# A gated feed-forward stage rewritten as one unrolled pipeline of 32 chunks

**Trace summary.** One profiled execution on the slowest core, in us unless ns is written; L12 is line 12 of the kernel. 1 busy time (PEld: TensorE's weight loads), 2 busy tenths in 40 slices (PEclk: granted clock), 3 DMA queues, 4 the chain that ended last, 5 costly groups with the idle time before them and its releaser, 6 DMA issues. The chain is left out here.

```text
span 4860.8 us, 73741 instructions
## 1 busy us (share of the span) xinstructions
PE 3983.4 (82%) x26062; PEld 3397.9 (70%) x26062; DVE 2617.9 (54%) x5856; ACT 1399.8 (29%) x4217; POOL 1254.5 (26%) x1748
## 2 busy tenths in 40 slices
PE   7999999993665999999579999977676859998685
PEld 5778878783543888888268888866554548887354
DVE  6777677774655555544735455456254344444632
ACT  2333333332333222222422222224211224443132
POOL 1111111101231333333023333333204720000075
PEclk9999999996877999999789999988888979999798
DMA  1000000000001000000010000010045930000497
GB/s 57 10 9 9 9 10 9 6 1 26 26 10 44 16 30 30 30 30 30 15 40 31 30 30 30 30 41 1 9 126 158 221 93 1 1 1 23 130 244 175
DMA packets 148533, 221.78 MB, mean 46 GB/s; under 512 B 25978, under 2 KB 102458, under 8 KB 147531
## 3 DMA queue, kind: packets, MB, share of 16 engines
q1 hardware_dynamic: 123434, 177.86, 11.4%
q0 software_dynamic: 24864, 40.91, 4.5%
HBM read 182.22 MB, written 36.50 MB: 45 GB/s over the span
## 5 line engine op out<-in xcount | busy, mean ns | idle before, releaser
L1557 PE MATMUL ssm_pBC<-ssm_x_inner_high,ssm_w_bc_high 128*128 128x256 f32 x2304 | 704.8, 306 | 37.6 <-POOL ssm_w_bc_low L1503 37.6
L1557 PE MATMUL ssm_pBC<-ssm_x_inner_high,ssm_w_bc_low 128*128 128x256 f32 x2304 | 645.1, 280 | 0.0
L1557 PE MATMUL ssm_pBC<-ssm_x_inner_low,ssm_w_bc_high 128*128 128x256 f32 x2304 | 645.0, 280 | 0.0
L1557 PEld LDWEIGHTS ssm_pBC<-ssm_x_inner_high,ssm_w_bc_high 128*128 128x128 f32 x2304 | 435.2, 189 | 51.5 <-issue 37.8
L1557 PEld LDWEIGHTS ssm_pBC<-ssm_x_inner_low,ssm_w_bc_high 128*128 128x128 f32 x2304 | 436.4, 189 | 2.4
L1557 PEld LDWEIGHTS ssm_pBC<-ssm_x_inner_high,ssm_w_bc_low 128*128 128x128 f32 x2304 | 434.2, 188 | 0.0
L1511 POOL TENSOR_TENSOR ssm_inv<-ssm_ssq_bounded,ssm_minus_half 128x8 f32<-128x8 f32 x96 | 158.1, 1647 | 760.8 <-DVE ssm_ssq_bounded L1728 760.6
L830 POOL TENSOR_TENSOR attn_a_oss_eps<-attn_a_oss,attn_a_eps_o 128x4 f32<-128x4 f32 x64 | 12.7, 199 | 945.3 <-ACT attn_a_sqo L752 945.3
L1503 POOL TENSOR_TENSOR ssm_w_bc_low<-ssm_w_bc,ssm_w_bc_high 128x1024 fp32r<-128x1024 f32 x78 | 186.4, 2391 | 186.5 <-ACT ssm_w_bc_high L1674 186.5
L1691 ACT ACTIVATE ssm_zth<-ssm_zt 128x256 f32<-128x256 f32 x96 | 40.0, 417 | 648.5 <-DVE ssm_zt L1765 648.5
L2327 POOL DMA_INDIRECT x_rows<-moe_exp_out,moe_token_of_slot x128 | 203.1, 1586 | 72.4 <-issue 34.7
(11 more groups left out here) (519 smaller groups left out, 11703.8 us busy)
## 6 DMA issues: line engine op xcount, KB each, us to landing
moe_w<-in_w13T SPq DMA_DIRECT2D x128, 352.0 KB, 4.2
ssm_w_bc<-in_xw_bc SPq DMA_DIRECT2D x78, 512.0 KB, 5.0
moe_w<-in_w2T SPq DMA_DIRECT2D x128, 192.0 KB, 5.0
attn_a_w_stage<-in_w_qkvg SPq DMA_DIRECT2D x56, 128.0 KB, 2.2
xn_rows<-moe_first_xn SPq DMA_DIRECT2D x2, 2560.0 KB, 9.6
x_rows<-moe_route_zero_rows SPq DMA_DIRECT2D x2, 2176.0 KB, 8.9
x_rows<-all_x SPq DMA_DIRECT2D x2, 2048.0 KB, 8.9
all_x<-x_rows SPq DMA_DIRECT2D x8, 512.0 KB, 7.0
```

What stands on the lines that cost most here:

```text
L1557: last = mm(pBC[q][:, h, :], ws[w_part][:, k, h, :], xm[x_part][:, k, ds((m % HB) * SEQ, SEQ)], start=(k + h + w_part + x_part == 0), stop ...
```

**Old kernel.**

| what | us |
|---|---|
| time, median of 3 runs (lowest to highest) | 4869.32 (4866.17 to 4872.04) |
| profiled execution: its time / its span | 4862.51 / 4860.8 |
| TensorE busy over the whole span | 3983.4 |
| VectorE busy over the whole span | 2617.9 |
| first feed-forward layer: first gate matmul starts | at 1251.5 |
| first feed-forward layer: last addition to x starts, and its length | at 1388.73, 0.48 |
| first feed-forward layer: silu product / h, each of 32, mean | 0.683 / 0.687 |
| second feed-forward layer: last gate matmul starts | at 3390.8 |

**Reference program.**

```python
def _L0_ffn_ref(x, w_gate_up, w_proj):
    ...
    wq_gu = ternary_quant(w_gate_up)
    gu = jnp.einsum('bsd,hd->bsh', x, wq_gu)
    gate, up = jnp.split(gu, 2, axis=-1)
    h = jax.nn.silu(gate) * up
    hn = rms_norm(h)
    wq_p = ternary_quant(w_proj)
    return jnp.einsum('bsh,dh->bsd', hn, wq_p)
...
x = x + _L0_ffn_ref(_layernorm(x, axis=-1), L0_ffn_w_gate_up, L0_ffn_w_proj)
```

**Patch.** The rounds become a written-out sequence of 32 chunks on every engine. Gate has three buffers, h and the squares three, the factor and its sum two. Gate and up have a semaphore each, so that the tanh starts when gate is there; gate of chunk i waits for the silu product of chunk i-3, up of chunk i for h of chunk i-2. The sum of the squares moves from GpSimd to VectorE. The projection is issued in halves of eight matmuls, half a token tile behind each chunk, ten chunks after the chunk it belongs to. The matrix products themselves, their sizes and their number stay. In the diff, longer runs of removed lines are cut to their first one; they stand in the listing above.

```diff
--- before.py
+++ after.py
@@ -957,165 +957,173 @@
 def ternary_ffn_block(nc, g, layer, guT, wpT, reloaded=None):
     NT = 512
     CH = H_FF // P
     NU = NT // P
     rounds = TOKENS // NT
+    STEPS = rounds * CH
+    LATE = 2
     two = range(2)
     with Scope(nc, layer) as s:
         xh, xl = s.sb("x_high", [P, KD, TOKENS], F32R), s.sb("x_low", [P, KD, TOKENS], F32R)
         hh = [s.sb(f"h_high{i}", [P, CH, NT], F32R) for i in two]
         hl = [s.sb(f"h_low{i}", [P, CH, NT], F32R) for i in two]
-        th, sg, h, sq = ([s.sb(f"{n}{i}", [P, NT]) for i in two] for n in ("tanh", "silu", "h", "h_square"))
+        th, sg = ([s.sb(f"{n}{i}", [P, NT]) for i in two] for n in ("tanh", "silu"))
+        h, sq = ([s.sb(f"{n}{i}", [P, NT]) for i in range(3)] for n in ("h", "h_square"))
         acc = [s.sb(f"square_sum{i}", [P, NT]) for i in two]
-        ssum, inv = s.sb("ssum", [P, NU]), s.sb("inv", [P, NU])
-        gate, up = ([s.ps(f"{n}{i}", [P, NT]) for i in two] for n in ("gate", "up"))
+        ssum, inv = ([s.sb(f"{n}{i}", [P, NU]) for i in two] for n in ("ssum", "inv"))
+        gate = [s.ps(f"gate{i}", [P, NT]) for i in range(3)]
+        up = [s.ps(f"up{i}", [P, NT]) for i in two]
         y = [s.ps(f"y{i}", [P, D]) for i in two]
         ss = s.ps("ss", [P, NU])
-        (x_high, x_low, gateup_ready, tanh_ready, h_ready, high_ready, squared, low_ready, summed, ss_ready, ss_copied,
...
+        (x_high, x_low, gate_out, up_out, tanh_ready, silu_ready, h_ready, high_ready, squared, low_ready, summed, ss_out,
+         ssum_ready, inv_ready, y_half, y_added) = (s.sem(n) for n in (
+             "x_high_ready", "x_low_ready", "gate_out", "up_out", "tanh_ready", "silu_ready", "h_ready", "high_ready", "squared",
+             "low_ready", "summed", "ss_out", "ssum_ready", "inv_ready", "y_half", "y_added"))
+        def halves_before(n):
+            return 2 * NU * n
+        def sums_to(b):
+            return b // CH * (CH - 1) + b % CH
         with nc.Block() as block:
             @block.tensor
             def _(pe):
                 mm = nc.tensor.matmul
+                def gate_up(i):
+                    m, j = i // CH, i % CH
+                    if j == 0:
+                        pe.wait_ge(x_low, m + 1)
+                    wait(pe, silu_ready, i - 2)
+                    for k in range(KD):
+                        for part in (xh, xl):
+                            last = mm(gate[i % 3][:], guT[:, k, j * P:(j + 1) * P], part[:, k, m * NT:(m + 1) * NT],
+                                      start=(k == 0 and part is xh), stop=(k == KD - 1 and part is xl))
+                    last.then_inc(gate_out, 1)
+                    wait(pe, h_ready, i - 1)
+                    for k in range(KD):
+                        for part in (xh, xl):
+                            last = mm(up[i % 2][:], guT[:, k, H_FF + j * P:H_FF + (j + 1) * P], part[:, k, m * NT:(m + 1) * NT],
+                                      start=(k == 0 and part is xh), stop=(k == KD - 1 and part is xl))
+                    last.then_inc(up_out, 1)
+                def sum_squares(n):
+                    pe.wait_ge(summed, (n + 1) * (CH - 1))
+                    wait(pe, ssum_ready, n)
+                    for u in range(NU):
+                        last = mm(ss[:, u:u + 1], acc[n % 2][:, u * P:(u + 1) * P], g.ones[:, 0:1], start=True, stop=True)
+                    last.then_inc(ss_out, 1)
+                def project(i):
+                    n, u, half = i // CH, (i % CH) // 2, i % 2
+                    if i % CH == 0:
+                        pe.wait_ge(low_ready, (n + 1) * CH)
+                    if half == 0:
+                        wait(pe, y_added, n * NU + u - 1)
+                    for j in range(half * CH // 2, (half + 1) * CH // 2):
+                        for part in (hh[n % 2], hl[n % 2]):
+                            last = mm(y[u % 2][:], part[:, j, u * P:(u + 1) * P], wpT[:, j, :],
+                                      start=(j == 0 and part is hh[n % 2]), stop=(j == CH - 1 and part is hl[n % 2]))
+                    last.then_inc(y_half, 1)
                 if reloaded is not None:
                     pe.wait_ge(reloaded, 32)
...
+                for i in range(STEPS + CH + LATE):
+                    if i < STEPS:
+                        gate_up(i)
+                    b = i - CH - LATE
+                    if b >= 0:
+                        project(b)
+                        if b % CH == 0:
+                            sum_squares(b // CH)
             @block.scalar
             def _(act):
+                F = nc.scalar.activation
                 for c in range(rounds):
-                    nc.scalar.activation(xh[:, :, c * NT:(c + 1) * NT], g.xT[:, :, c * NT:(c + 1) * NT], ACT.Copy).then_inc(x_high, 1)
...
+                    F(xh[:, :, c * NT:(c + 1) * NT], g.xT[:, :, c * NT:(c + 1) * NT], ACT.Copy).then_inc(x_high, 1)
+                for i in range(STEPS + 1):
+                    if i < STEPS:
+                        act.wait_ge(gate_out, i + 1)
+                        wait(act, silu_ready, i - 1)
+                        F(th[i % 2][:], gate[i % 3][:], ACT.Tanh, scale=0.5).then_inc(tanh_ready, 1)
+                    b = i - 1
+                    if b >= 0:
+                        m, j = b // CH, b % CH
+                        act.wait_ge(h_ready, b + 1)
+                        wait(act, y_half, halves_before(m - 2) + 2 * NU - (1 if j < CH // 2 else 0))
+                        F(hh[m % 2][:, j, :], h[b % 3][:], ACT.Copy).then_inc(high_ready, 1)
+                        if b >= 3:
+                            wait(act, summed, sums_to(b - 3 if (b - 3) % CH else b - 2))
+                        F(sq[b % 3][:], h[b % 3][:], ACT.Square).then_inc(squared, 1)
             @block.gpsimd
             def _(pool):
-                def round_(n, p, back, front):
...
+                for n in range(rounds):
+                    pool.wait_ge(ssum_ready, n + 1)
+                    wait(pool, y_added, (n - 1) * NU)
+                    nc.gpsimd.tensor_tensor(inv[n % 2][:], ssum[n % 2][:], g.minus_half[:, 0:NU], ALU.pow).then_inc(inv_ready, 1)
             @block.vector
             def _(dve):
-                st = Steps(dve, dve_steps)
                 V = nc.vector
+                def low(b):
+                    m, j = b // CH, b % CH
+                    dve.wait_ge(high_ready, b + 1)
+                    wait(dve, y_half, halves_before(m - 2) + 2 * NU - (1 if j < CH // 2 else 0))
+                    V.tensor_tensor(hl[m % 2][:, j, :], h[b % 3][:], hh[m % 2][:, j, :], ALU.subtract).then_inc(low_ready, 1)
+                def add_square(b):
+                    m, j = b // CH, b % CH
+                    if j == 0:
+                        return
+                    dve.wait_ge(squared, b + 1)
+                    wait(dve, summed, m * (CH - 1) + j - 1)
+                    if j == 1:
+                        wait(dve, ss_out, m - 1)
+                    V.tensor_tensor(acc[m % 2][:], sq[(b - 1) % 3][:] if j == 1 else acc[m % 2][:], sq[b % 3][:],
+                                    ALU.add).then_inc(summed, 1)
                 for c in range(rounds):
                     dve.wait_ge(x_high, c + 1)
                     V.tensor_tensor(xl[:, :, c * NT:(c + 1) * NT], g.xT[:, :, c * NT:(c + 1) * NT],
                                     xh[:, :, c * NT:(c + 1) * NT], ALU.subtract).then_inc(x_low, 1)
...
+                for i in range(STEPS + CH + LATE):
+                    b = i - CH - LATE
+                    if i < STEPS:
+                        dve.wait_ge(tanh_ready, i + 1)
+                        wait(dve, h_ready, i - 1)
+                        V.scalar_tensor_tensor(out=sg[i % 2][:], in0=th[i % 2][:], scalar=1.0, in1=gate[i % 3][:],
+                                               op0=ALU.add, op1=ALU.mult).then_inc(silu_ready, 1)
+                    if 1 <= i <= STEPS:
+                        low(i - 1)
+                    if i < STEPS:
+                        dve.wait_ge(up_out, i + 1)
+                        dve.wait_ge(silu_ready, i + 1)
+                        wait(dve, squared, i - 2)
+                        wait(dve, low_ready, i - 2)
+                        V.tensor_tensor(h[i % 3][:], sg[i % 2][:], up[i % 2][:], ALU.mult).then_inc(h_ready, 1)
+                    if 1 <= i <= STEPS:
+                        add_square(i - 1)
+                    if b >= 0 and b % CH == 0:
+                        n = b // CH
+                        dve.wait_ge(ss_out, n + 1)
+                        wait(dve, inv_ready, n - 1)
+                        V.tensor_scalar(ssum[n % 2][:], ss[:], 1.0 / H_FF, 4 * EPS_F32, ALU.mult, ALU.add).then_inc(ssum_ready, 1)
+                    if b >= 0 and b % 2 == 1:
+                        n, u = b // CH, b % CH // 2
+                        xt = g.x[:, n * NU + u, :]
+                        dve.wait_ge(inv_ready, n + 1)
```

(32 more changed lines are left out.)

**Forecast.** TensorE and VectorE were taken as nearly balanced; a layer's 27, 64, 10 and 3 to 9 us make 104 to 110 us instead of 137.7, so 56 to 67 us less in both layers: 4808 us, range 4788 to 4832.

**Effect.** Change in run time: -1.6%.

The changed kernel takes 4790.59 us (median of 4 runs, 4787.38 to 4801.06) against 4868.43 us for the kernel before it: 77.8 us less, a ratio of 0.9843 with a 95% interval of 0.9826 to 0.9860. The profiled execution took 4787.38 us at a span of 4785.6 us. The first feed-forward layer, from its first gate matmul (1252.08) to the end of its last addition (1351.74), takes 99.7 us instead of 137.7 us; twice the difference, 76.0 us, is the difference of the two spans, 75.2 us, but for 0.8 us.

The account below looks back on a forecast made before the run.

Parts of the forecast that it names:

- TensorE's stops at the output banks are what the change removes: First feed-forward layer: TensorE, the longest engine, stands still 13.9 us ahead of projections until VectorE has emptied an output bank.
- a low part of h (h less its rounded copy) of 1.59 us beside GpSimd's additions, 0.68 us without: VectorE in the feed-forward layers: low part takes 1.59 us while GpSimd adds squares, 0.68 us without; mean 1.11 us.
- The slower outcome that was named: Feed-forward layers: low part keeps 1.59 us, VectorE needs 3.9 us a chunk, layer 141 us, kernel 4877 us; slower chance 0.03.
- 2.80 us for a chunk with half a tile: Feed-forward chunk with half a tile's projection: TensorE 2.80 us at full clock, VectorE 2.7 to 3.0 us, so nearly balanced.
- 22 chunks of 2.9 us: Feed-forward layer's twenty-two chunks after the first ten: 2.9 us each, 64 us of the layer's estimate.
- ten chunks without projection at VectorE's 2.7 us, 27 us: Feed-forward layer's ten chunks without projection: VectorE sets 2.7 us each, 27 us of the layer's estimate.
- 3 to 9 us for the first chain, the last factor and low clock: Feed-forward layer: 3 to 9 us added for the first chain, the last factor and stretches of lower clock.
- ten halves: End of a feed-forward layer: ten half tiles of projection at 0.96 us each, 10 us of the layer's estimate.

**Why the prediction was right, and where its sum was off.**

The forecast was 4808 us, a range of 4788 to 4832 us and faster with a chance of 0.95. Measured were 4790.59 us: the direction held and the range too, near its lower end; the gain is 77.8 us where 60 us were forecast.

**The main cause.** The largest single part of the gain, about half, comes from doing away with TensorE's stops at the two output banks of the projection, which a late normalization factor caused. Before the change, the factor of a round stood in GpSimd's queue behind square additions of the next round. Its sum was there at 1282.14 us and the factor was begun at 1289.85 us; VectorE could not empty the output banks, TensorE stopped 4.65 us and went on with matmuls at the lower of its two clock levels (0.21 us from start to start instead of 0.12 us). This came three times in each of two layers, once at each turn from one round to the next. With nothing changed in the old kernel but the factor's place in that queue, 39.6 us of the 77.8 us were won; TensorE's stops ahead of projections fell from 13.9 to 1.1 us in a layer, and the granted clock in the 20 us around a turn rose from 0.83 to 1.00. In the trace that run's first layer took 119.3 us instead of 137.7 us. The Trainium skill (PSUM — Partial Sum Buffer, Engine vs sequencer instructions) says that GpSimd's queue is strictly first in, first out; the trace agrees, as the factor waited 7.7 us with its input ready.

**The other half.** With the projection issued in whole token tiles instead of halves of one, the changed kernel took 4810.4 us, so the even spread is worth about 23 us by the medians. In the traces each layer took 9.0 to 9.1 us longer, 4.7 us of it after the last gate matmul had begun (19.4 instead of 14.7 us): at the end of the layer, halves of earlier rounds cover the making of the last sum and low part. With two gate banks and the tanh behind up it took 4799.22 us, so these are worth about 12 us by the medians, at the edge of what the runs resolve, and 3.4 us in each layer of the traces. By the medians 39.6, 23 and 12 us make nearly the 77.8 us; by the two layers of the traces the three make 38, 18 and 7 us of 76 us, so some 13 us belong to no part that was tried alone. The parts also overlap, and neither sum is a proof: the late factor put back into the changed kernel, with the square additions on GpSimd, costs only some 9 us (4795.58 us against 4788.01 us for the same kernel without it, each beside its own runs of the old kernel), as TensorE, which has chunks in hand when VectorE waits, stops only 2.4 us in a layer for h. So the change removes the stops twice over: the factor comes early, and the new order bears a late one at that small price.

**Step: TensorE's stops at the output banks are what the change removes.** Right: 13.9 us became none. All of TensorE's waits in the first layer fell from 31.7 us (13.9 for the banks, 8.0 for h, 6.0 for the last sum, 3.8 at the start) to 5.7 us (none, 1.5, none and 3.8, and 0.4 for a low part); that is 26.0 of the layer's 38.0 us. The other 12 us are rate: the same 544 matmuls kept TensorE busy for 109.1 us before and 97.2 us after, at a mean granted clock of 0.89 and 0.97. But the prediction did not ask why the bank was emptied late, and named GpSimd's adding beside VectorE's low part instead.

**Step: a low part of h (h less its rounded copy) of 1.59 us beside GpSimd's additions, 0.68 us without, as what decides between faster and slower.** The slowing is real, but it is not the main cause. With the factor early and the low part at 1.196 us in the mean, longer than before, the old kernel won 39.6 us. With the square additions on VectorE and the low part at 0.684 us, it won 32.1 us; there VectorE paid for the additions about what it saved on the low parts, so this run does not price the slow low part. Putting the additions back on GpSimd in the changed kernel left its time (4788.01 us), but also left the low part at 0.686 us. So no run shows what a slow low part costs by itself; a share of the 8.0 us of waiting for h before the change may be due to it. The slower outcome that was named, a low part that keeps its 1.59 us for 4877 us, did not come: the additions are on VectorE, the low part takes 0.686 us, and even with them on GpSimd the new order keeps it there.

**Step: 2.80 us for a chunk with half a tile, TensorE and VectorE nearly balanced.** Right. The timeline of the changed kernel has 1.84 us from gate to the projection behind up, and the tanh follows its predecessor by 2.79 us. From the eleventh gate (1275.10) to the end of the last chunk (1339.82) it takes 64.7 us; 64 us were forecast, as 22 chunks of 2.9 us. That this term came out so close is in part luck: 22 chunks of 2.79 us are 61.4 us, and most of the rest is the matmuls that add up the squares, which the forecast did not list. They make the distance of two chunks some 0.9 us longer at each of three turns.

```profile
1337.03 0.40 PE L1005 MATMUL L_ffn_gate<-L_ffn_x_high,L_ffn_weights_guT 128*128 128x512 f32 x1
...
1338.87 0.28 PE L1030 MATMUL L_ffn_y<-L_ffn_weights_wpT,L_ffn_h_high 128*128 128x256 f32 x1
```

**The term that was too large: ten chunks without projection at VectorE's 2.7 us, 27 us.** They took 23.0 us (1252.08 to 1275.10), although the first twelve matmuls ran at the lower clock (0.43 us from start to start instead of 0.23 us). The 2.7 us was the lower end of a range that held half an output addition, which these chunks have not, and it charged VectorE's operations at nearly their length; they take 0.68 us but start 0.60 us apart in a row, so the four of a chunk take 2.40 us:

```profile
1265.53 0.68 DVE L1080 TENSOR_TENSOR L_ffn_h_low<-L_ffn_h,L_ffn_h_high 128x512 fp32r<-128x512 f32 x1
1266.13 0.68 DVE L1111 TENSOR_TENSOR L_ffn_h<-L_ffn_silu,L_ffn_up 128x512 f32<-128x512 f32 x1
1266.73 0.68 DVE L1090 TENSOR_TENSOR L_ffn_square_sum<-L_ffn_square_sum,L_ffn_h_square 128x512 f32<-128x512 f32 x1
1267.33 0.68 DVE L1102 SCALAR_TENSOR_TENSOR L_ffn_silu<-L_ffn_tanh,L_ffn_gate 128x512 f32<-128x512 f32 x1
```

**The second term that was too large: 3 to 9 us for the first chain, the last factor and low clock.** From the end of the last chunk to the end of the layer it took 11.9 us, of which 10 us had been counted as ten halves; 1.9 us are left. The halves cover the last factor, and from 1277 us to the end the granted clock is 1.00. With 23.0 and 64.7 us before it, that makes the 99.7 us of the layer, where 104 to 110 us were forecast; this is why the gain was larger than 60 us.

**What to carry to other kernels.**

A small operation that frees the longest engine's buffers must not stand in a queue behind work of the next round: compare, in the timeline, when its input is ready and when it begins. The work ahead of it need not be long, as the queue also waits for that work's inputs: here 5.2 of 7.7 us. Before a gain is ascribed to a slow instruction, ask whether the longest engine waits for it; here half of the gain came while the low part was longer than before. Work held back by more than a round and handed out evenly gives slack against late results and fills the end of a stage.

**What was not expected of the hardware.**

Whether GpSimd's additions slow VectorE depends on where the operands lie: beside them the low part, which reads two tensors from SBUF, took 1.59 us instead of 0.68 us, while h, with one operand from a matmul bank, took its usual 0.68 us. The Trainium skill (SBUF — State Buffer, Who interferes with whom) states this: a VectorE instruction with two SBUF inputs contends with a GpSimd instruction that reads SBUF, one with at most one, outside the two-port modes, does not. The trace agrees. In the kernel before, GpSimd's addition had begun 0.24 us ahead of the low part that started at 1300.00 us and took 1.59 us:

```profile
1299.76 1.29 POOL L1068 TENSOR_TENSOR L_ffn_square_sum<-L_ffn_square_sum,L_ffn_h_square 128x512 f32<-128x512 f32 x1 [8.89 <-ACT L_ffn_h_square L1053]
```

The order counts too: in the changed kernel with the additions on GpSimd, a low part that began 0.48 us ahead of the addition (1305.03 and 1305.51 us) took 0.68 us, and the addition 1.36 us; over that layer the low part took 0.686 us in the mean, beside 28 additions as before.
